# First group of a top-32 max-aggregation: its column split moved to 7168, its maxima set between other rows, the next pass started on half a chunk

## The chip, the core and the metric

The kernel runs on one core of one Trainium2 chip. The metric is device time in microseconds (us), the median of several executions, lower is better. Engines are called TensorE (PE in the rows), VectorE (DVE), ScalarE (ACT), GpSimd (POOL) and SyncE (SP). A name followed by q, as in POOLq, is that engine's sequencer.

## The reference, cut to what matters

Four graph layers over 8192 nodes with 128 features and one sparse 8192 x 8192 matrix `adj`, in which about eight entries of a row besides the diagonal are not zero.

```
h = relu(layernorm(x));  x = x + relu((inv_deg * A') @ h @ W0.T + b0)        # layer 0
h = relu(layernorm(x));  x = x + hyperbolic_mean(adj, h @ W1)                # layer 1
h = relu(layernorm(x)) @ W2.T + b2                                           # layer 2
_, topk = top_k(adj, 32);  x = x + max(h[topk], axis=1)
h = relu(layernorm(x));  x = x + expmap(relu(log(mean(adj, h)) @ W3 + b3))   # layer 3
```

Layer 2 is the one that matters here. For each row it takes the elementwise maximum of the rows of `h` at the columns of the row's 32 greatest entries. Only about eight of these are nonzero; the rest are the first zero columns, so they are covered by a running maximum over the first 64 rows of `h` (the "prefix").

## The kernel before, in words

The 8192 rows are 64 tiles of 128 rows, 16 groups of four tiles, and eight spans of two groups (`NSG = 8`). There are three passes over the matrix, all on TensorE.

1. **First pass** (to 1470 us): `adj` is read, transposed, stored transposed in memory (`adj_turned`) and multiplied for layer 0. VectorE finds each row's nonzero columns (`pick`), whose numbers go into lists.
2. **Second pass** (to 2411 us): layer 1, one span after another (`turned_pass` on TensorE, line 752). When a span's sums are there, VectorE and ScalarE work out its rows of layer 1 and then of `h` in `l1_rows`, a chain of short steps in which VectorE asks ScalarE for a root, a logarithm or a square and waits. In the code each such wait is a `yield`, and the places are numbered from 1 on: 7 stands behind line 1792, 8 behind 1796, 11 behind 1810, 12 behind 1814. The span's rows of `h` are then stored into the table `h_table` in memory (line 1040, semaphore `table_stored[s]`).
3. **Third pass** (from 2536 us, line 784): layer 3, 16 chunks of four tiles of columns. Chunk c needs the finished `x` of its four tiles, hence layer 2's maxima of group c, and each chunk is multiplied into all eight spans. Two sets of PSUM banks are used in turn, and VectorE takes the sums out (`add_sums`).

**The gathers.** Rows of `h_table` are fetched by index: one indirect DMA of GpSimd (line 508) fetches 128 rows, one for each partition. The lists of a group are its "own" lists, a fixed number of places for each of its four tiles, and a "pool" list shared by the four tiles, of which only as many gathers run as the fullest partition of the group needs, rounded up to one of a few branches (`NEAR_CUTS` = 5, 6, 8, 12; `FAR_CUTS` = 12, 14, 17, 22). Ahead of every second gather stands a short `memset` (line 519) that waits for the one before it. Each group has two lists, near and far columns. For groups 1 to 15 near means the first 2048 columns, gathered during the second pass (`near_group`), and far the rest, gathered in the third.

**Group 0** is needed first and is cut the other way round. Its far list holds columns 0 to 6143 (`LATE = 6` spans), is gathered from `early_table` while the last spans are still being worked on, with six own rows a tile (`FAR_OWN`), and is reduced in `early_group`. Its near list holds columns 6144 to 8191 and the prefix row, is gathered when the last span is stored, and is reduced in `late_tile`, which also adds to `x`.

**Order around the change.** All engines run in program order. GpSimd: near gathers of group 15; wait for table rows 2 to 5; early own gathers; early pool gathers; wait for table rows 6 and 7; late gathers; far gathers of groups 1, 2, ... VectorE: `l1_rows(7)`; `early_group`, whose end stages the far list of group 1 (`stage_list(17)`, which releases GpSimd's far gathers); `merge_base` of the last four groups (line 1647); four `late_tile`s with line 1735 between; far rows of group 1; `add_sums` of chunk 0 with the `far_tile`s of group 1 between (lines 1691, 1695, 1703). Staging group 1's list overwrites the index tile and the masks of group 0's far list, so it has to follow the last use of these.

Of the kernel before, what the change touches and what calls it, by code (L numbers as in the profile page):

```python
# [4 lines left out]
P = 128  # L5
TPG = 4
GROUP = TPG * P
PIECE = 512
# [3 lines left out]
NEAR = 4  # L12
ROUNDS_ALL = TOPK // 8
NEAR_OWN, NEAR_POOL = 3, 12
FAR_OWN, FAR_POOL = 6, 22
NEAR_CUTS = [5, 6, 8, NEAR_POOL]
# [4 lines left out]
CT = 4  # L21
# [54 lines left out]
def build(nc, x, adj, alpha, w0, b0, w1, w2, b2, w3, b3, out):  # L76
# [14 lines left out]
    LATE = 6  # L91
# [28 lines left out]
    with ctx:  # L120
# [33 lines left out]
        idx_own = [sb(f"idx_own{i}", [P, TPG * FAR_OWN], u32) for i in range(2)]  # L154
# [31 lines left out]
        idle_end = sb("idle_end", [P, 384], u8)  # L186
# [16 lines left out]
        early_own, early_pool = slots(28, OWN_F), slots(6, FAR_POOL)  # L203
# [6 lines left out]
        late_own, late_pool = late_slots(0, OWN_N), late_slots(OWN_N, NEAR_POOL)  # L210
        late_kept = late_slots(OWN_N + NEAR_POOL, NEAR_POOL)
# [5 lines left out]
        extra = slots(0, TOPK)  # L217
        pfx = D[:, 71 * P:72 * P].rearrange("p (k f) -> p k f", f=PREFIX)
# [251 lines left out]
        def _(pool):  # L470
# [42 lines left out]
            RESTS_N, RESTS_F = rests(0, OWN_N + NEAR_POOL), rests(0, OWN_F + FAR_POOL)  # L513
            NO_REST = None

            def rest(so_far, held):
                pool.wait_ge(rested, so_far + (rests(0, held) + 1))
                pool.sem_inc(carrier["pool"], 1)
                pool.memset(idle_end[:, :], 0).then_inc(rested, 1)  # L519
# [47 lines left out]
            pool.memset(idle_end[:, :], 0).then_inc(rested, 1)  # L567
# [8 lines left out]
            for s in range(SGG, LATE):  # L576
# [6 lines left out]
                         NEAR_RESTS, OWN_F)  # L583
# [17 lines left out]
            pool_gathers(late_pool, table, idx_pool[0], n, NEAR_CUTS, late_gathered, NO_REST, OWN_N)  # L601

            with pool.Fori(0, (NG - 2) // 2) as i:
                for k in range(2):
                    n = pool.value_load(CTL[0:1, 1, bass.ds(i * 2 + (k + 1), 1)], min_val=1, max_val=FAR_POOL)
                    far_gathers(k + 1, n, i * 2 + (NG + k + 2), i * 2 + (k + 2),
                                i * (2 * RESTS_F) + ((k + 1) * RESTS_F + NEAR_RESTS))
            n = pool.value_load(CTL[0:1, 1, NG - 1:NG], min_val=1, max_val=FAR_POOL)
            far_gathers(NG - 1, n, 2 * NG, NG, (NG - 1) * RESTS_F + NEAR_RESTS)

        @block.tensor
        def _(pe):
# [165 lines left out]
            def span_half(i, j, par, h, kk):  # L778
                slot = 2 * h + kk
                pe.wait_ge(piece_loaded[slot], i * (16 * NSG) + j * 16 + (par * 8 * NSG + loaded(PIECES_L1)))  # L780
                for b in range(2):
                    jj = 2 * kk + b
                    for r in range(TSG):
                        last = nc.tensor.matmul(acc(h, r), block_of(slot, b, r), Hc[par][:, jj, :],  # L784
                                                start=(jj == 0 and opens(r)), stop=(jj == CT - 1 and closes(r)))
                last.then_inc(piece_multiplied, 1)

            def chunk_spans(i, par):
                pe.wait_ge(tiles_made, i * (2 * CT) + (par + 1) * CT)
                pe.sem_inc(carrier["pe"], 1)  # L790
                with pe.Fori(0, NSG // 2) as j:
                    for h in range(2):
                        pe.wait_ge(sums_added, i * (2 * NSG) + j * 2 + (par * NSG + h + 1))
                        for kk in range(2):
                            span_half(i, j, par, h, kk)

            def chunk_products():
                with pe.Fori(0, CHUNKS // 2 - 1) as i:
                    for par in range(2):
                        chunk_spans(i, par)  # L800
                chunk_spans(CHUNKS // 2 - 1, 0)
# [26 lines left out]
            def last_chunk():  # L828
                i, par = CHUNKS // 2 - 1, 1
                pe.wait_ge(tiles_made, CHUNKS * CT)  # L830
                for s in range(NSG):
                    pe.wait_ge(sums_added, (CHUNKS - 1) * NSG + s + 1)
                    for kk in range(2):
                        span_half(i, s // 2, par, s % 2, kk)
# [345 lines left out]
        def _(dve):  # L1180
# [89 lines left out]
            def pick(g):  # L1270
# [4 lines left out]
                near, far = (slice(0, NEAR), slice(NEAR, NPC)) if g else (slice(NPC - NEAR, NPC), slice(0, NPC - NEAR))  # L1275
                parts = ((near, 0, NEAR_OWN), (far, 8, FAR_OWN))
# [59 lines left out]
                pk.mark(v.tensor_scalar(sp[:, 10, :], s4[:, 9, :], -float(NEAR_OWN), 0.0, ALU.add, ALU.max))  # L1336
# [28 lines left out]
                for into, (_, to, count) in zip((IDXN[:, ts, 1:], IDXF[:, ts, :]), parts):  # L1365
# [169 lines left out]
            def stage_list(q):  # L1535
# [9 lines left out]
                mark(v.tensor_copy(idx_own[par][:, 0:held], own.rearrange("p t k -> p (t k)")))  # L1545
# [60 lines left out]
            def early_group():  # L1606
                n = dve.value_load(CTL[0:1, 1, 0:1], min_val=1, max_val=FAR_POOL)
                dve.wait_ge(table_stored[0], 16)
                dve.wait_ge(head_stored, 16)
                dve.wait_ge(early_own_gathered, 16 * OWN_F)  # L1610
                dve.sem_inc(carrier["dve"], 1)
                for r in range(TPG):
                    own = early_own[:, r * FAR_OWN:(r + 1) * FAR_OWN, :]
                    link(v.tensor_reduce(gmax, own.rearrange("p k f -> p f k"), AX.X, ALU.max))
                    link(v.scalar_tensor_tensor(AGG[:, r, :], AGG[:, r, :], OWNM[:, r:r + 1], gmax, ALU.add, ALU.max))
# [479 lines left out]
```

## Time and profile before

| | |
|---|---|
| median of 3 executions | 3620.86 us (3619.2 to 3623.95) |
| the profiled execution: its own time, its span | 3622.68 us, 3620.9 us |
| mean granted TensorE clock in it | 0.969 of full speed |
| busy share of the span | TensorE 92%, VectorE 70%, GpSimd 69%, ScalarE 44% |

The span runs from the first to the last instruction; 1.8 us of the profiled time lie around it. All times of rows below are counted from the span's start. TensorE is busy nearly throughout except between the second and the third pass.

### The profile page before, as it was taken

The page shows a single profiled execution, that of the slowest core. Times are in us where ns is not written, and L with a number is a line of the kernel's source. Part 1 is how long each engine was busy: PE and PEld are TensorE (multiplying, and loading weights), DVE is VectorE, ACT ScalarE, POOL GpSimd, SP SyncE. Part 2 cuts the span into 40 slices and gives each one's busy share as a digit, 9 for nine tenths or more (in the row PEclk, how much of TensorE's full clock was granted, in tenths as well). Part 3 has the DMA queues.
Part 4 walks back from the last instruction along what each step waited for, and adds up shares of the span by engine and source line. Part 5 has one row for each costly group of instructions (what it writes and reads, how often), then busy time and mean ns, then how long its engine had stood idle before and what let it go on. Part 6 is the DMA issues. An engine that isn't in the chain of part 4 may idle for free.

```text
span 3620.9 us, 77053 instructions
## 1 busy us (share of the span) xinstructions
PE 3338.5 (92%) x29444; PEld 3316.9 (92%) x29444; DVE 2551.1 (70%) x5491; ACT 1607.9 (44%) x3554; POOL 2505.2 (69%) x2509
## 2 busy tenths in 40 slices
PE   6999999999999999999999999960899998999894
PEld 6999999999999999999999999960899998999894
DVE  6688888888888888530147656557787877878767
ACT  5777887887887887331222212222111111212124
POOL 3999998998998998200087666755787778778400
PEclk9999999999999999999999999985999999999997
DMA  6999999999999999888899999961788998889781
GB/s 211 393 397 389 387 379 367 385 382 361 390 382 367 388 386 365 312 292 293 289 342 331 327 329 333 329 233 39 268 306 303 321 323 305 296 310 337 269 291 57
DMA packets 401362, 1155.53 MB, mean 319 GB/s; under 512 B 36717, under 2 KB 56110, under 8 KB 401006
## 3 DMA queue, kind: packets, MB, share of 16 engines
q1 hardware_dynamic: 360096, 1082.21, 82.2%
q0 software_dynamic: 31360, 64.29, 5.8%
q10 hardware_dynamic: 9550, 4.69, 0.4%
q8 instruction: 174, 2.85, 0.3%
q14 instruction: 182, 1.49, 0.1%
HBM read 874.19 MB, written 276.86 MB: 318 GB/s over the span
## 4 chain that ended last, share of the span: by engine, by line
PE 65%; DVE 13%; POOL 12%; issue 5%; DMA 2%; ACT 2%; POOLq 0%; DVEq 0%; ACTq 0%; SPq 0%
PE psU L668 21%; PE psT L752 19%; PE psT L656 10%; POOL D L508 7%; PE psU L752 6%; PE psT L784 6%; POOL idle_end L519 2%; PE psU L784 2%; DVE agg L1695 2%; POOL ATS L508 2%; DMA adj_turned<-ATS 2%; DVE D L1482 1%; DVE HT L1691 1%; DVE W L1695 1%; DVE GR L1854 1%
## 5 line engine op out<-in xcount | busy, mean ns | idle before, releaser
L500 POOL TENSOR_TENSOR D<-D,iota 128x512 f32<-128x512 f32 x1024 | 1311.3, 1313 | 105.1 <-ACT D L911 83.9
L668 PE MATMUL psU<-HB,ATS 128*128 128x129 f32 x8192 | 1005.9, 276 | 18.7 <-ACT ATS L904 15.8
L668 PEld LDWEIGHTS psU<-HB,ATS 128*128 128x128 f32 x8192 | 957.0, 192 | 27.8 <-ACT ATS L904 19.9
L784 PE MATMUL psT<-ATS,PIECES 128*128 128x129 f32 x6144 | 787.3, 279 | 140.1 <-ACT ATS L1070 74.0
L784 PEld LDWEIGHTS psT<-ATS,PIECES 128*128 128x128 f32 x6144 | 741.4, 195 | 145.5 <-issue 113.4
L1482 DVE MAX8 D<-D 128x8 f32<-128x512 f32 x1024 | 643.0, 683 | 238.8 <-POOL D L500 231.0
L752 PE MATMUL psT<-GR,PIECES 128*128 128x129 f32 x6144 | 769.9, 275 | 1.1 <-issue 1.1
L508 POOL DMA_INDIRECT D<-h_table,idx_own x624 | 630.5, 1010 | 149.1 <-issue 101.4
L752 PEld LDWEIGHTS psT<-GR,PIECES 128*128 128x128 f32 x6144 | 727.2, 192 | 1.3 <-issue 1.3
L904 ACT ACTIVATE ATS<-psT 128x512 f32<-128x512 f32 x1024 | 555.7, 596 | 255.9 <-PE psT L656 208.5
L911 ACT ACTIVATE D<-PIECES 128x1024 f32<-128x1024 f32 x512 | 543.8, 1062 | 31.7 <-DVE D L1482 31.7
L656 PE MATMUL psT<-ident,PIECES 128*128 128x128 f32 x4096 | 531.9, 273 | 0.0
L656 PEld LDWEIGHTS psT<-ident,PIECES 128*128 128x128 f32 x4096 | 466.1, 142 | 0.1
L784 PE MATMUL psU<-ATS,PIECES 128*128 128x129 f32 x2048 | 315.8, 277 | 0.0
L752 PE MATMUL psU<-GR,PIECES 128*128 128x129 f32 x2048 | 312.3, 275 | 0.0
L519 POOL MEMSET idle_end<- 128x384 uint8 x485 | 211.2, 435 | 141.9 <-DVEq L60 99.6
L784 PEld LDWEIGHTS psU<-ATS,PIECES 128*128 128x128 f32 x2048 | 273.7, 194 | 0.0
L752 PEld LDWEIGHTS psU<-GR,PIECES 128*128 128x128 f32 x2048 | 269.8, 192 | 0.0
L1054 ACT ACTIVATE junk_rows<-X 128x128 f32<-128x128 f32 x64 | 19.8, 310 | 528.6 <-DVE X L1728 473.9
L508 POOL DMA_INDIRECT D<-h_table,idx_pool x215 | 210.8, 981 | 49.6 <-issue 34.6
L1854 DVE TENSOR_TENSOR GR<-psT,GR 128x387 f32<-128x387 f32 x240 | 122.5, 552 | 125.5 <-PE psU L784 117.0
L1695 DVE TENSOR_REDUCE agg<-HT 128x128 f32<-128x896 f32 (+2 forms) x120 | 187.5, 1562 | 4.1
(411 smaller groups left out, 2739.1 us busy)
## 6 DMA issues: line engine op xcount, KB each, us to landing
PIECES<-adj_turned SPq DMA_DIRECT2D x512, 1024.0 KB
PIECES<-in_adj SPq DMA_DIRECT2D x256, 1024.0 KB
adj_turned<-ATS SPq DMA_DIRECT2D x512, 512.0 KB, 7.7
D<-h_table,idx_own POOLq DMA_INDIRECT x624
h_table<-HB ACTq DMA_DIRECT2D x8, 512.0 KB, 6.6
D<-h_table,idx_pool POOLq DMA_INDIRECT x215, 2.5
out_x<-X SPq DMA_DIRECT2D x3, 1024.0 KB, 5.1
ATS<-h_table,idx_pool POOLq DMA_INDIRECT x117
```

Source lines behind the costliest of these rows:

```text
L500: pool.tensor_tensor(key, key, iota[:, :], ALU.mult).then_inc(keyed, 1)
L508: pool.indirect_dma_start(slot, None, rows, bass.IndirectOffsetOnAxis(ap=index, axis=0)).then_inc(done, inc)
L519: pool.memset(idle_end[:, :], 0).then_inc(rested, 1)
L656: last = nc.tensor.transpose(psT[h][:, b * GROUP + r * P:b * GROUP + (r + 1) * P], pieces[n % SLOTS][:, r, x0:x0 + P], ident[:, :])
L668: last = nc.tensor.matmul(sum4(r), AT[K % NAT][:, b * GROUP + r * P:b * GROUP + (r + 1) * P], HB[:, j, :], start=(j == 0 and r % 2 == 0), ...
L752: last = nc.tensor.matmul(acc(s % 2, r), block_of(q % SLOTS, b, r), GR[:, j, :], start=(j == 0 and opens(r)), stop=(j == NT - 1 and closes ...
L784: last = nc.tensor.matmul(acc(h, r), block_of(slot, b, r), Hc[par][:, jj, :], start=(jj == 0 and opens(r)), stop=(jj == CT - 1 and closes(r)))
L904: nc.scalar.activation(AT[K % NAT][:, half], psT[K % 2][:, half], ACT.Copy).then_inc(pair_copied, 1)
L911: nc.scalar.activation(KEY[n % NKEY][:, rows, :], pieces[n % SLOTS][:, rows, :], ACT.Sign)\
L1482: last = v.max(cand[g % 2][:, c, r, :], KEY[n % NKEY][:, r, :])
L1695: v.tensor_reduce(part_max[k], kept[:, 0:size, :].rearrange("p k f -> p f k"), AX.X, ALU.max)\
L1854: last = v.tensor_tensor(sums, acc_rows(m % 2, n), sums, ALU.add)
```

## The change

The split of group 0 moves from column 6144 to 7168 (`LATE` 6 to 7). Its far list now covers seven spans and takes the prefix row with it: 4 x 7 = 28 own gathers instead of 24. Its near list covers one span with two own rows a tile (`LATE_OWN`): 8 own gathers instead of 16. GpSimd waits for table rows 2 to 6 instead of 2 to 5 before the early gathers. `early_group` is taken apart into `early_own_row` and `early_pool_row`, and of its pieces some are put at the numbered waits of `l1_rows(7)`: own rows 0 to 2 at 7, own row 3 at 8, the merges of groups 12 and 13 at 11, pool row 0 at 12. Pool rows 1 to 3, the merges of groups 14 and 15 and the staging follow behind. The own rows of `late_tile` become two pairwise maxima instead of a reduction. In the third pass, chunk 0's first two spans are begun when two of the chunk's four tiles are made. The tile of the `memset` moves into `D`, at the same size.

```diff
-    LATE = 6
+    LATE = 7
+    LATE_PIECES = (NSG - LATE) * SGW // PIECE
...
+        OWN_E, OWN_L = TPG * (1 + FAR_OWN), TPG * LATE_OWN
+        early_own, early_pool = slots(28, OWN_E), slots(6, FAR_POOL)
...
+                split = NEAR if g else NPC - LATE_PIECES
+                near, far = slice(0, split), slice(split, NPC)
+                if g == 0:
+                    near, far = far, near
+                near_own_count = NEAR_OWN if g else LATE_OWN
...
+            def first_chunk():
+                pe.wait_ge(tiles_made, CT // 2)
+                pe.wait_ge(sums_added, 1)
+                span_half(0, 0, 0, 0, 0).then_inc(piece_multiplied, 1)
+                pe.wait_ge(sums_added, 2)
+                span_half(0, 0, 0, 1, 0)
+                pe.wait_ge(tiles_made, CT)
+                span_half(0, 0, 0, 0, 1).then_inc(piece_multiplied, 2)
+                span_half(0, 0, 0, 1, 1).then_inc(piece_multiplied, 1)
+                for s in range(2, NSG):
+                    pe.wait_ge(sums_added, s + 1)
+                    for kk in range(2):
+                        span_half(0, s // 2, 0, s % 2, kk).then_inc(piece_multiplied, 1)
...
+            def early_own_row(r):
+                if r == 0:
+                    dve.wait_ge(table_stored[0], 16)
+                    dve.wait_ge(head_stored, 16)
+                    dve.wait_ge(early_own_gathered, 16 * OWN_E)
+                    dve.sem_inc(carrier["dve"], 1)
+                own = early_own[:, r * (1 + FAR_OWN):(r + 1) * (1 + FAR_OWN), :]
+                link(v.tensor_reduce(gmax, own.rearrange("p k f -> p f k"), AX.X, ALU.max))
+                link(v.scalar_tensor_tensor(AGG[:, r, :], AGG[:, r, :], OWNM[:, r:r + 1], gmax, ALU.add, ALU.max))
+
+            def early_pool_row(r):
+                if r == 0:
+                    dve.wait_ge(early_pool_gathered, 16 * FAR_POOL)
+                    dve.sem_inc(carrier["dve"], 1)
                 n = dve.value_load(CTL[0:1, 1, 0:1], min_val=1, max_val=FAR_POOL)
...
+                parts_max(r, n, FAR_CUTS, early_pool, early_kept, keep[1][:, r, :], AGG[:, r, :],
+                          NEARS + r * (TURNS // 2), NEARS + r * TURNS)
+                dve.wait_ge(pool_reduced, NEARS + (r + 1) * TURNS)
...
-                own = late_own[:, r * (1 + NEAR_OWN):(r + 1) * (1 + NEAR_OWN), :]
-                link(v.tensor_reduce(gmax, own.rearrange("p k f -> p f k"), AX.X, ALU.max))
-                link(v.tensor_tensor(AGG[:, r, :], AGG[:, r, :], gmax, ALU.max))
+                for k in range(LATE_OWN):
+                    link(v.tensor_tensor(AGG[:, r, :], AGG[:, r, :], late_own[:, r * LATE_OWN + k, :], ALU.max))
...
+            def beside_last_rows(at):
+                if at == 7:
+                    for r in range(3):
+                        early_own_row(r)
+                if at == 8:
+                    early_own_row(3)
+                if at == 11:
+                    for g in range(SGG * (LATE - 1), SGG * LATE):
+                        merge_base(g)
+                if at == 12:
+                    early_pool_row(0)
...
-                    if s == NSG - 1:
-                        early_group()
...
+                early_pool_row(1)
+                for g in range(SGG * LATE, NG):
+                    merge_base(g)
+                for r in range(2, TPG):
+                    early_pool_row(r)
+                stage_list(NG + 1)
                 dve.sem_inc(far_pool_free, 2)
```

GpSimd, ahead of the early own gathers; line 578 before and 582 after is the register load that stands behind the waits for the table. Before:

```order
L578 TENSOR_LOAD CTL [waits table_stored4,table_stored5,table_stored3,table_stored2]
L578 ISA x2
L519 MEMSET idle_end 128x384 [waits idx_staged,rested]
L508 DMA D<-h_table,idx_own 128x128 x2
L519 MEMSET idle_end 128x384 [waits rested]
```

and with the change:

```order
L582 TENSOR_LOAD CTL [waits table_stored5,table_stored4,table_stored6,table_stored3,table_stored2]
L582 ISA x2
L523 MEMSET D 128x384 [waits idx_staged,rested]
L511 DMA D<-h_table,idx_own 128x128 x2
L523 MEMSET D 128x384 [waits rested]
```

The row of the load has gained `table_stored6`, and 28 own gathers follow it instead of 24.

VectorE, in `l1_rows(7)` between lines 1792 and 1803 of before, which are 1823 and 1834 after. Before:

```order
L1792 TENSOR_TENSOR sm<-sm 128x8 [waits dve_step]
L1796 TENSOR_SCALAR sm<-sm 128x8 [waits dve_step,from_act]
L1803 RECIPROCAL sm<-sm 128x8 [waits dve_step,from_act]
L1804 TENSOR_TENSOR sm<-sm 128x8 [waits dve_step]
L1805 TENSOR_TENSOR HB<-HB,sm 128x8x128 [waits dve_step]
```

and with the change:

```order
L1823 TENSOR_TENSOR sm<-sm 128x8 [waits dve_step]
L1644 TENSOR_REDUCE agg<-D 128x128 [waits dve_step,early_own_gathered,table_stored0,head_stored]
L1645 SCALAR_TENSOR_TENSOR HB<-HB,OWNM,agg 128x128 [waits dve_step]
L1644 TENSOR_REDUCE agg<-D 128x128 [waits dve_step]
L1645 SCALAR_TENSOR_TENSOR HB<-HB,OWNM,agg 128x128 [waits dve_step]
L1644 TENSOR_REDUCE agg<-D 128x128 [waits dve_step]
L1645 SCALAR_TENSOR_TENSOR HB<-HB,OWNM,agg 128x128 [waits dve_step]
L1827 TENSOR_SCALAR sm<-sm 128x8 [waits from_act,dve_step]
L1644 TENSOR_REDUCE agg<-D 128x128 [waits dve_step]
L1645 SCALAR_TENSOR_TENSOR HB<-HB,OWNM,agg 128x128 [waits dve_step]
L1834 RECIPROCAL sm<-sm 128x8 [waits dve_step,from_act]
```

Four own rows now stand inside the chain of the last table rows, and the first of them brings the wait for `early_own_gathered` with it.

## Rows read from the trace of the kernel before

**Rows 1.** The chain that ended last, 2501 to 3050 us, shares by line; longest piece

```profile
by line: POOL D L508 46.8%; issue 24.9%; POOL idle_end L519 14.4%; POOL ATS L508 11.9%; DMA ATS<-h_table,idx_pool 0.8%; POOLq L605 0.7%; POOLq L518 0.6%; POOLq L540 0.2%; POOLq L517 0.2%; POOLq L603 0.1%; POOLq L555 0.1%; POOLq L559 0.0%; P
...
3049.39 4.54 DMA ATS<-h_table,idx_pool
```

**Rows 2.** TensorE's timeline: start us, length us, line, instruction, [idle before, its releaser]

```profile
2536.18 2.94 PE L784 MATMUL psT<-ATS,PIECES 128*128 128x129 f32 x12 [74.05 <-ACT ATS L1070]
```

**Rows 3.** VectorE's timeline at the third pass's start, same columns

```profile
2538.62 1.47 DVE L1678 TENSOR_REDUCE agg<-D 128x128 f32<-128x768 f32 x1 [0.71 <-DMA D<-h_table,idx_own]
...
2560.24 1.09 DVE L1691 TENSOR_TENSOR HT<-ATS,iota 128x896 f32<-128x896 f32 x1 [12.06 <-DMA ATS<-h_table,idx_pool]
```

**Rows 4.** ScalarE's timeline: table rows of spans 6 and 7 sent to memory

```profile
2397.51 0.37 ACTq L1040 DMA_DIRECT2D h_table<-HB  x1
...
2462.89 0.37 ACTq L1040 DMA_DIRECT2D h_table<-HB  x1
```

**Rows 5.** DMA issues, 2390 to 2412 us: size, us to landing

```profile
h_table<-HB ACTq DMA_DIRECT2D x1, 512.0 KB, 6.9
```

**Rows 6.** Line 1040's eight stores: time to landing

```profile
DMA to landing us min/median/max: 3.2/6.6/16.2
```

**Rows 7.** GpSimd's timeline 2369 to 2502 us

```profile
2369.58 0.42 POOL L519 MEMSET idle_end<- 128x384 uint8 x1 [11.62 <-DVEq L60]
...
2402.29 0.94 POOL L508 DMA_INDIRECT D<-h_table,idx_own  x1 [0.30 <-issue]
...
2413.87 0.42 POOL L519 MEMSET idle_end<- 128x384 uint8 x1 [10.64 <-DVEq L1602]
...
2432.60 0.94 POOL L508 DMA_INDIRECT D<-h_table,idx_pool  x1 [0.30 <-issue]
...
2468.18 0.94 POOL L508 DMA_INDIRECT GR<-h_table,idx_own  x1 [34.63 <-issue]
...
2501.24 0.42 POOL L519 MEMSET idle_end<- 128x384 uint8 x1 [1.19 <-DVEq L60]
```

**Rows 8.** The page's DMA issues: count, us to landing

```profile
D<-h_table,idx_pool POOLq DMA_INDIRECT x215, 2.5
```

**Rows 9.** VectorE's timeline: last table rows, idle before each in brackets

```profile
2432.28 0.17 DVE L1792 TENSOR_TENSOR sm<-sm 128x8 f32<-128x8 f32 x1
...
2438.56 0.17 DVE L1796 TENSOR_SCALAR sm<-sm 128x8 f32<-128x8 f32 x1 [6.11 <-ACTq L60]
...
2441.65 0.20 DVE L1803 RECIPROCAL sm<-sm 128x8 f32<-128x8 f32 x1 [2.92 <-ACT sm L866]
...
2452.53 0.20 DVE L1814 RECIPROCAL sm<-sm 128x8 f32<-128x8 f32 x1 [5.24 <-ACT sm L1027]
...
2458.55 0.69 DVE L1819 TENSOR_TENSOR HB<-psY,bias 128x512 f32<-128x512 f32 x1 [5.82 <-PE psY L721]
```

**Rows 10.** VectorE's timeline: first group's far rows, then merges and late tiles

```profile
2464.52 0.35 DVE L1615 SCALAR_TENSOR_TENSOR HB<-HB,OWNM,agg 128x128 f32<-128x128 f32 x1
...
2470.93 1.09 DVE L1691 TENSOR_TENSOR D<-D,iota 128x896 f32<-128x896 f32 x1 [0.46 <-DVE HB L1615]
...
2472.06 1.66 DVE L1695 TENSOR_REDUCE agg<-D 128x128 f32<-128x896 f32 x1
...
2498.05 0.18 DVE L1545 CAST idx_own<-IDXF 128x24 uint32<-128x24 uint16 x1 [0.22 <-DVE HB L1703]
...
2500.99 4.66 DVE L1647 SCALAR_TENSOR_TENSOR HB<-HB,OWNM,ATS 128x128 f32<-128x128 f32 x16 [0.16 <-DVE iota L1562]
...
2507.37 1.02 DVE L1633 TENSOR_REDUCE agg<-GR 128x128 f32<-128x512 f32 x1 [1.71 <-issue]
...
2513.61 1.02 DVE L1633 TENSOR_REDUCE agg<-GR 128x128 f32<-128x512 f32 x1 [0.46 <-DVE X L1641]
```

**Rows 11.** VectorE's timeline: a tile of a group with 17 shared rows

```profile
2619.05 0.83 DVE L1691 TENSOR_TENSOR HT<-D,iota 128x640 f32<-128x640 f32 x1 [1.89 <-DMA D<-h_table,idx_pool]
...
2626.90 0.29 DVE L1703 TENSOR_TENSOR agg<-agg,HB 128x128 f32<-128x128 f32 x1
```

More of the change, by code:

```diff
@@ L153, in build @@
         POOLF = sb("POOLF", [P, NG, FAR_POOL], u16)
-        idx_own = [sb(f"idx_own{i}", [P, TPG * FAR_OWN], u32) for i in range(2)]
+        idx_own = [sb(f"idx_own{i}", [P, TPG * (1 + FAR_OWN)], u32) for i in range(2)]
         idx_pool = [sb(f"idx_pool{i}", [P, FAR_POOL], u32) for i in range(2)]
@@ L217, in build @@
         extra = slots(0, TOPK)
+        idle = D[:, 70 * P:70 * P + 96].bitcast(u8)
         pfx = D[:, 71 * P:72 * P].rearrange("p (k f) -> p k f", f=PREFIX)
@@ L518, in rest @@
                 pool.sem_inc(carrier["pool"], 1)
-                pool.memset(idle_end[:, :], 0).then_inc(rested, 1)
+                pool.memset(idle, 0).then_inc(rested, 1)
             def own_gathers(ring, rows, index, done, so_far):
@@ L566, in _ @@
             pool.wait_ge(head_stored, 16)
-            pool.memset(idle_end[:, :], 0).then_inc(rested, 1)
+            pool.memset(idle, 0).then_inc(rested, 1)
             with pool.Fori(0, (NG - 2) // 2) as i:
@@ L600, in _ @@
             own_gathers(late_own, table, idx_own[0], late_gathered, NO_REST)
-            pool_gathers(late_pool, table, idx_pool[0], n, NEAR_CUTS, late_gathered, NO_REST, OWN_N)
+            pool_gathers(late_pool, table, idx_pool[0], n, NEAR_CUTS, late_gathered, NO_REST, OWN_L)
             with pool.Fori(0, (NG - 2) // 2) as i:
@@ L783, in span_half @@
                     for r in range(TSG):
[L784 removed]
+                        last = nc.tensor.matmul(acc(h, r), block_of(slot, b, r), Hc[par % 2][:, jj, :],
                                                 start=(jj == 0 and opens(r)), stop=(jj == CT - 1 and closes(r)))
[L786 removed]
+                return last
             def chunk_spans(i, par):
@@ L1274, in pick @@
                 base = basep if g < NG - 1 else cbase
-                near, far = (slice(0, NEAR), slice(NEAR, NPC)) if g else (slice(NPC - NEAR, NPC), slice(0, NPC - NEAR))
-                parts = ((near, 0, NEAR_OWN), (far, 8, FAR_OWN))
+                split = NEAR if g else NPC - LATE_PIECES
[3 more added lines that the diff above has]
+                near_own_count = NEAR_OWN if g else LATE_OWN
+                parts = ((near, 0, near_own_count), (far, 8, FAR_OWN))
                 kn = keys[:, near, :, :].rearrange("p c r e -> p (c r e)")
@@ L1364, in pick @@
                                                ALU.is_gt, ALU.max))
-                for into, (_, to, count) in zip((IDXN[:, ts, 1:], IDXF[:, ts, :]), parts):
+                for into, (_, to, count) in zip((IDXN[:, ts, 1:1 + near_own_count], IDXF[:, ts, :]), parts):
                     pk.mark(v.tensor_tensor(into, topd[:, :, to:to + count],
@@ L1544, in stage_list @@
                 key, o1, o2, o3, at_row, empty = [over[:, k, 0:count] for k in range(6)]
-                mark(v.tensor_copy(idx_own[par][:, 0:held], own.rearrange("p t k -> p (t k)")))
+                if q == NG - 1:
+                    early = idx_own[par][:, 0:OWN_E].rearrange("p (t k) -> p t k", t=TPG)
+                    mark(v.tensor_copy(early[:, :, 0:1], IDXN[:, ts, 0:1]))
+                    mark(v.tensor_copy(early[:, :, 1:], own))
+                elif q == NG:
+                    mark(v.tensor_copy(idx_own[par][:, 0:OWN_L].rearrange("p (t k) -> p t k", t=TPG),
+                                       own[:, :, 1:1 + LATE_OWN]))
+                else:
+                    mark(v.tensor_copy(idx_own[par][:, 0:held], own.rearrange("p t k -> p (t k)")))
                 link(v.tensor_copy(key, pooled))
```

48 lines of the change are left out of this document (18 added, 30 removed).

## Prediction

> **What bounds the kernel now.** I read the chain that ended last first, then the waits where the chain changes engine, then the order of instructions in the 130 us between the second pass and the third.
>
> From 2501 us to 3050 us the chain is GpSimd's alone [rows 1]: its gathers of line 508, the short memsets between them, and its own issue time add up to almost all of that stretch, until at 3049 the landing of the last gather of a group releases VectorE. No other engine's work stands in it. So in the third pass the far gathers, one group after another, are the clock, and the time at which they may begin decides the end. Before the change that is 2501.24 [rows 7]: GpSimd waited 1.19 us for VectorE's staging of group 1's list. The 74 us that TensorE idles before its first product at 2536.18 [rows 2] look like the larger prize, but VectorE waits 12.06 us for group 1's gathers at 2560.24 [rows 3], and TensorE, with only two sets of banks, can't go beyond the spans that VectorE takes out behind that wait.
>
> The price of the change is thus how it moves the staging of group 1's list, at the end of a chain on VectorE: last table rows, far rows of group 0, staging.
>
> **The change, step by step.**
>
> *The early own gathers begin later.* GpSimd now waits for the table rows of span 6 too. Their store is issued at 2397.51 [rows 4] and lands 6.9 us later [rows 5], at 2404.4. Behind it GpSimd loads a register; from the last store at 2462.89 to the first late gather at 2468.18 [rows 4, 7] are 5.3 us with a landing of at least 3.2 [rows 6], so this costs 0 to 2.1; I take 0.8. Start: 2405.2, against 2369.58 before [rows 7].
>
> The Trainium skill, "DMA: Bandwidth & Descriptors", section on the anatomy of one DMA, gives about 2.0 us plus the bytes over 436 GB/s: for 512 KB an estimate of 3.2 us instead of 6.9, by which everything below would be 3.7 us less. The row is this very store under this load, and it goes into the sum; the shortest of the eight stores [rows 6] gives the same lower end from the trace.
>
> *They last longer.* 24 own gathers took from 2369.58 to 2402.29 + 0.94, 2.80 us a pair. 28 take 39.3 us, to 2444.5; the last begins 1 us before and lands 2.5 us after its start [rows 8], at 2446.0.
>
> *VectorE waits at place 7.* It gets there at 2432.45 [rows 9] and now finds the wait for the own gathers: 13.6 us. Behind it stand all remaining steps of the last table rows, and ScalarE and TensorE, which answer them. Then three own rows, each a reduction of 7 x 128 (1.66) and a line 1615 (0.35) [rows 10] with two gaps of 0.03: 6.2 us. Line 1796 starts at 2452.2 instead of 2438.56: **+13.6**. The 6.11 us of idle time [rows 9] that were to cover the rows lie within the wait and cover nothing.
>
> *Own row 3 at 8 and the merges at 11* cost nothing: 2.05 us under the 2.92 of waiting for ScalarE ahead of line 1803, and half of line 1647's 4.66, 2.3 us, under the 5.24 ahead of line 1814 [rows 9, 10]. Without that cover they would cost 4.4.
>
> *Pool row 0 at 12.* The matrix of the reference gives, for 0 to 7167, at most 16 shared entries in a partition (14 for 0 to 6143, where the trace shows 14 gathers), hence the branch of 17. GpSimd's 14 took 2413.87 to 2432.60 + 0.94, 1.40 each [rows 7], so 17 take 23.8 us behind the own ones, and the last lands at 2470. VectorE arrives at 2452.73 + 13.6 = 2466.3 and waits 3.7. A tile with 17 takes three parts instead of two, 2619.05 to 2627.19, 8.14 us [rows 11], plus some 0.5 ahead of it, as 0.46 before [rows 10]: done at 2478.6. Line 1819 would otherwise have run at 2458.55 + 13.6 = 2472.2; **+6.4** more. TensorE's second product then waits only for its bank, for which I give back 0.5 (an estimate). The last store is at 2462.89 + 19.5 = **2482.4**.
>
> *What is left behind the table rows.* Before, from the store at 2462.89: own rows to 2470.93, pool rows to 2498.05, staging to 2500.83 [rows 10]: 37.9 us. After: three pool rows of 8.14 and a gap with a register load, 0.5 to 1.3, taken as 0.7 (26.5), the merges of groups 14 and 15 (2.5), staging (2.9): 31.9. **-6.0.**
>
> Far gathers of group 1 begin at 2501.24 + 19.5 - 6.0 = 2514.7: **+13.5**. GpSimd is free by then: last store plus 5.3 is 2487.7, and 13 late gathers (8 own, and a branch of 5 for at most 4 shared entries) at 1.4 end at 2506.
>
> *Late tiles and the third pass's start.* Late tiles begin 1.7 us behind the merges before [rows 10], and behind staging now: 2516.0. A tile took 6.24 (2507.37 to 2513.61). Two maxima of 0.29 (as line 1703 [rows 11]) instead of 1.02 + 0.29 save 0.7; three shared rows fewer, 0.13 each for the sum and 0.21 for the maximum by the slopes between sizes [rows 10, 11], save 1.0: 4.5 us a tile. The second tile's scale (line 1735) follows the third late tile in VectorE's order, so TensorE starts at about 2530, 6 us earlier than now. It gains nothing: span 2 needs span 0's sums, which VectorE takes out behind group 1's own rows (their landing at 2538.6 [rows 3] becomes 2552), and span 3 needs what follows far tile 4 (2560.24 becomes 2573.7).
>
> *The rest*: the near lists of groups 1 to 15, the memset's place and the sizes in group 0's `pick` change by at most a VectorE instruction or two of 0.2 us, under waits. Zero.
>
> The sum: the profiled execution's 3622.68 + 13.5 = 3636.2; it lies 1.8 above the median, 3620.86, so I forecast **3634.4** for a median.
>
> **Bounds.** Landing at 3.2 instead of 6.9: -3.7; at 16.2, the longest of the eight: +9.3. Register load: -0.8 to +1.3. Gaps: -0.6 to +1.8. GpSimd's gathers beside a working VectorE: group 1's 24 took 2501.24 to 2538.62, 37.4 us with landing, against 35.2 in the early list: +2.2 or nothing. The Trainium skill, "SBUF — State Buffer", on who interferes with whom, says that some VectorE operations lock GpSimd out of a shared port pair and so hold up its descriptors, which speaks against work set beside gathers; the 2.2 is the most that the rows allow it. The likeliest case alone: 3629 to 3641.
>
> **Rivals.**
> 1. *The own rows are there when VectorE comes to place 7* (not slower). Then place 7 costs nothing, pool row 0 finds its gathers (2413.87 + 23.8 + 1.1 = 2439) and exceeds its 5.82 us of cover by 2.8; with -6.0 behind it the far gathers come 3.2 earlier: **3617.7**. It decides if the own gathers begin by 2391.7, 12.7 us ahead of the landing above. For it: before, they were done by 2405. Against it: `table_stored6` in GpSimd's order. Chance 0.08.
> 2. *The lateness is absorbed*: between the waits at 2560 and at 3049 [rows 1, 3] VectorE has its gathers in stock, and if half or more of the 13.5 us came out of that stock, the end would move by 0 to 6.8: **3621 to 3628**. Against it: the chain never leaves GpSimd in that time, so it has nothing to catch up from, and VectorE's and TensorE's side is 13.5 late as well through far tile 4. Chance 0.09.
> 3. *The store of span 6 lands late*, up to 16.2 us, since its DMA engines also carry the second pass: **up to 3643.7**. The 6.9 of this store before [rows 5] speaks against it. Chance 0.06.
>
> My forecast has 0.77. A difference of 0.2%, 7.2 us, is about what a measurement of this kernel can tell from none. Slower by more (above 3628.1): the forecast nearly whole and rival 3, 0.82. Within: rivals 1 and 2 for the most part and the forecast's lowest end, 0.14. Faster (below 3613.6) would need rival 1 with TensorE's earlier start carried through besides, 0.04. Range 3624 to 3643: it leaves out rival 1, part of rival 2 and the last of rival 3.
>
> **What the profile after would show.** Right: VectorE's line 1644 at about 2446 with some 13 us of idle time before it, released by gathers; line 1827 near 2452; line 1850's sum (line 1819 before) near 2479; the last store near 2482; group 1's first far memset near 2515; TensorE's first line 789 product near 2530, and a new idle time in front of its third and fourth span; the chain still on GpSimd to about 3063. Wrong: line 1644 at 2432 without a wait, a first far memset at or before 2501, or a chain that from 2540 on stands on TensorE.

## The result: slower by 0.43%, as forecast

| | before | after |
|---|---|---|
| median of the runs, us | 3619.97 (3619.2 to 3623.95, 6 runs) | 3636.36 (3633.46 to 3637.43, 6 runs) |
| profiled execution, us | 3622.68 | 3637.18 |
| first memset of the third pass on GpSimd, us | 2501.24 [rows 7] | 2514.59 |

The ratio is 1.0043, with a 95% interval of 1.003 to 1.0056. The forecast was 3634.4, with a range of 3624 to 3643.

VectorE after the change, in the last table rows and behind them (the columns are those of [rows 9]; lines 1827, 1834, 1845 and 1850 are what 1796, 1803, 1814 and 1819 were):

```profile
2429.80 0.17 DVE L1823 TENSOR_TENSOR sm<-sm 128x8 f32<-128x8 f32 x1
2443.98 1.66 DVE L1644 TENSOR_REDUCE agg<-D 128x128 f32<-128x896 f32 x1 [14.01 <-DMA D<-h_table,idx_own]
...
2450.22 0.40 DVE L1827 TENSOR_SCALAR sm<-sm 128x8 f32<-128x8 f32 x1
...
2453.17 0.20 DVE L1834 RECIPROCAL sm<-sm 128x8 f32<-128x8 f32 x1 [0.36 <-ACT sm L885]
...
2464.12 0.20 DVE L1845 RECIPROCAL sm<-sm 128x8 f32<-128x8 f32 x1 [2.85 <-ACT sm L1046]
2469.61 0.83 DVE L1722 TENSOR_TENSOR D<-D,iota 128x640 f32<-128x640 f32 x1 [5.29 <-issue]
...
2477.79 0.69 DVE L1850 TENSOR_TENSOR HB<-psY,bias 128x512 f32<-128x512 f32 x1
2480.71 0.69 DVE L1850 TENSOR_TENSOR HB<-psY,bias 128x512 f32<-128x512 f32 x1 [2.23 <-PE psY L726]
2482.19 0.83 DVE L1722 TENSOR_TENSOR D<-D,iota 128x640 f32<-128x640 f32 x1 [0.78 <-issue]
...
2490.34 2.31 DVE L1678 SCALAR_TENSOR_TENSOR HB<-HB,OWNM,ATS 128x128 f32<-128x128 f32 x8
2493.81 0.90 DVE L1722 TENSOR_TENSOR D<-D,iota 128x640 f32<-128x640 f32 x1 [1.16 <-issue]
...
2503.15 0.82 DVE L1722 TENSOR_TENSOR D<-D,iota 128x640 f32<-128x640 f32 x1 [1.25 <-issue]
...
2510.87 0.29 DVE L1734 TENSOR_TENSOR HB<-agg,HB 128x128 f32<-128x128 f32 x1
2511.50 0.18 DVE L1576 CAST idx_own<-IDXF 128x24 uint32<-128x24 uint16 x1 [0.33 <-DVE HB L1734]
...
2515.98 0.62 DVE L1665 TENSOR_TENSOR HB<-HB,GR 128x128 f32<-128x128 f32 x2 [1.79 <-issue]
```

The second row is the new wait: VectorE was done with line 1823 and stood at place 7 from 2429.97, and got its own gathers 14.01 us later. The idle times that [rows 9] shows ahead of lines 1796 and 1803 (6.11 and 2.92) are 0 and 0.36 now: ScalarE has nothing late to deliver, it is VectorE that is late. Line 1722 at 2469.61 is pool row 0, ahead of which VectorE stood idle for 5.29 us: it had to wait for the early pool gathers, which GpSimd ended at 2466.90, and then to load a register and branch. Line 1850 at 2477.79 stands behind this row, and TensorE's last table product behind line 1850.

GpSimd's timeline, and ScalarE's two stores that it waits for, in the same stretch:

```profile
2402.27 0.42 POOL L523 MEMSET D<- 128x384 uint8 x1 [46.41 <-DMA h_table<-HB]
...
2487.07 1.49 POOL L511 DMA_INDIRECT GR<-h_table,idx_own  x1 [20.17 <-issue]
...
2514.59 0.42 POOL L523 MEMSET D<- 128x384 uint8 x1 [10.56 <-DVEq L61]
```

```profile
2395.44 0.37 ACTq L1059 DMA_DIRECT2D h_table<-HB  x1
...
2481.44 0.37 ACTq L1059 DMA_DIRECT2D h_table<-HB  x1
```

The early gathers begin at 2402.27 in place of 2369.58, the last table store goes out at 2481.44 in place of 2462.89, and the third pass begins 13.35 us later. In front of it GpSimd idles 10.56 us for VectorE's list, where it waited 1.19 [rows 7].

TensorE's timeline at the begin of the third pass:

```profile
2528.38 2.95 PE L789 MATMUL psT<-ATS,PIECES 128*128 128x129 f32 x12 [47.70 <-ACT ATS L1089]
...
2561.15 2.95 PE L789 MATMUL psT<-ATS,PIECES 128*128 128x129 f32 x12 [16.74 <-DVE GR L1902]
...
2580.71 2.95 PE L789 MATMUL psT<-ATS,PIECES 128*128 128x129 f32 x12 [10.02 <-DVE GR L1902]
```

It begins 7.8 us earlier than in [rows 2], and then stands for 16.74 and 10.02 us in front of its next spans: the gain of the first row is spent again in the second and third (shown by e2, below).

### The profile page after: what moved, and what is told of

The parts are those of the page before. It is cut to its first block, busy times and chain, and to the rows that moved or that the text cites. A ratio compares the mean times of both kernels' runs of the same rounds, so it can differ in the third digit from the quotient of the medians.

```text
span 3635.4 us, 77049 instructions
## 1 busy us (share of the span) xinstructions
PE 3343.3 (92%) x29444; PEld 3322.7 (91%) x29444; DVE 2544.4 (70%) x5504; ACT 1609.1 (44%) x3554; POOL 2499.5 (69%) x2509
## 4 chain that ended last, share of the span: by engine, by line
PE 70%; DVE 19%; POOL 4%; issue 3%; ACT 1%; DMA 1%; DVEq 1%; POOLq 0%; SPq 0%; ACTq 0%
PE psU L673 20%; PE psT L757 19%; PE psT L789 10%; PE psT L661 10%; PE psU L757 6%; DVE agg L1726 4%; PE psU L789 3%; DVE HT L1722 3%; POOL D L511 3%; DVE D L1505 2%; DVE GR L1904 1%; DVE W L1726 1%; POOL D L523 1%; POOL D L503 1%; DVE agg L1731 1%
## 5 line engine op out<-in xcount | busy, mean ns | idle before, releaser
L673 PE MATMUL psU<-HB,ATS 128*128 128x129 f32 x8192 | 1005.4, 276 | 19.6 <-ACT ATS L923 16.4
L673 PEld LDWEIGHTS psU<-HB,ATS 128*128 128x128 f32 x8192 | 957.1, 192 | 27.8 <-ACT ATS L923 20.7
L523 POOL MEMSET D<- 128x384 uint8 x489 | 213.0, 436 | 178.0 <-DVEq L61 102.7
```

Source lines behind the costliest of these rows:

```text
L523: pool.memset(idle, 0).then_inc(rested, 1)
L673: last = nc.tensor.matmul(sum4(r), AT[K % NAT][:, b * GROUP + r * P:b * GROUP + (r + 1) * P], HB[:, j, :], start=(j == 0 and r % 2 == 0), ...
```

## The experiments

Each kernel ran beside the kernel before on the same chip, in three groups on three chips: e1 to e4 with a median before of 3618.99 us (25 runs), e5 to e8 with 3619.35 (25 runs), e9 to e11 with 3618.58 (16 runs). Kernels of different groups are best compared by their ratios. "Begin" is GpSimd's first memset of the third pass in the profiled execution, and "difference" is that execution's time less its begin.

| kernel | begin, us | profiled execution, us | difference | median, us | ratio to before, 95% |
|---|---|---|---|---|---|
| before | 2501.24 | 3622.68 | 1121.4 | see above | 1 |
| changed | 2514.59 | 3637.18 | 1122.6 | 3636.36 | 1.003 to 1.0056 |
| e1 all early rows behind the table | 2513.55 | 3632.35 | 1118.8 | 3627.17 | 1.0015 to 1.0034 |
| e2 first chunk whole | 2514.32 | 3634.36 | 1120.0 | 3636.29 | 1.0036 to 1.0063 |
| e3 before, waiting for row 6 | 2499.72 | 3622.14 | 1122.4 | 3618.91 | 0.9994 to 1.0012 |
| e4 split at 6144 | 2492.41 | 3607.87 | 1115.5 | 3609.29 | 0.9967 to 0.9986 |
| e5 own rows at 11 and 12 | 2507.28 | 3626.82 | 1119.5 | 3627.38 | 1.0013 to 1.0034 |
| e6 changed, loop written out | 2514.51 | 3631.34 | 1116.8 | 3631.34 | 1.0025 to 1.0053 |
| e7 e4, loop written out | 2491.88 | 3612.97 | 1121.1 | 3611.10 | 0.997 to 0.9988 |
| e8 before, loop written out | 2497.67 | 3618.07 | 1120.4 | 3616.31 | 0.9985 to 1.0003 |
| e9 early rows not late | 2497.99 | 3613.41 | 1115.4 | 3616.36 | 0.9988 to 1.0006 |
| e10 list ahead of the pool rows | 2482.77 | 3601.67 | 1118.9 | 3604.09 | 0.9948 to 0.9975 |
| e11 e1, loop written out | 2509.99 | 3627.09 | 1117.1 | 3627.91 | 1.0017 to 1.0041 |

The difference is the main reading: over begins from 2482.77 to 2514.59 us, 31.8 us apart, what follows the begin took 1115.4 to 1122.6 us in every kernel. Begin and end move together; what is left is a scatter of some 4 us to either side.

### Is it the wait? (e9)

```diff
-    early_table = table[0:HEAD + LATE * SGW, :]
+    early_table = x[0:HEAD + LATE * SGW, :]
...
-            for s in range(SGG, LATE):
+            for s in range(SGG, LATE - 1):
                 pool.wait_ge(table_stored[s], 16)
...
-            for s in range(LATE, NSG):
+            for s in range(LATE - 1, NSG):
                 pool.wait_ge(table_stored[s], 16)
```

> The changed kernel as it is, but its early gathers read rows of the input x, which is in HBM from the start, and not of the table, so GpSimd need not wait for the store of table row 6 ahead of them (the maxima of the first group are then over other rows than the reference's; all else is computed and placed as in the changed kernel). This takes away the lateness alone. Theory (the 14.0 us that VectorE waits at place 7 pass whole to the end): no wait at place 7, every later table row and store 14 us earlier, the third pass's first pause at 2500 to 2502 in place of 2514.6, and the time 3620 to 3625. Rival A (VectorE has slack behind place 7 that would take the wait up): 2510 to 2515 and 3632 to 3637. Rival B (the rows' own work, not the wait, is the cost): the wait goes and the first pause stays within 4 us of 2514.6.

VectorE's and GpSimd's rows:

```profile
2431.79 1.68 DVE L1644 TENSOR_REDUCE agg<-D 128x128 f32<-128x896 f32 x1 [0.36 <-DVE sm L1823]
...
2438.08 0.17 DVE L1827 TENSOR_SCALAR sm<-sm 128x8 f32<-128x8 f32 x1
...
2453.33 0.82 DVE L1722 TENSOR_TENSOR D<-D,iota 128x640 f32<-128x640 f32 x1 [1.38 <-issue]
```

```profile
2497.99 0.42 POOL L523 MEMSET D<- 128x384 uint8 x1 [9.79 <-DVEq L61]
```

The wait is gone, line 1827 runs where line 1796 ran before the change (2438.56), the third pass begins 16.6 us earlier than in the changed kernel, and the median falls by 20.0 us (the ratio to before from 1.0043 to 0.9997). Both lie below the ranges expected (2500 to 2502, 3620 to 3625), since lateness cost more than the 14.0 us of the one wait: pool row 0 stands 1.38 us there and not 5.29, and 16.6 is near the 17.9 that the two waits make. Rivals A and B fall. With the lateness away, the rest of the change is worth nothing that can be measured: 3616.36 against 3618.58, interval 0.9988 to 1.0006. This is also the world of the prediction's rival 1, which has the own rows in time, a begin 3.2 us earlier than before (2498.0) and 3617.7 us: the same sum with the lateness taken out came true too.

### Is it the later gathers themselves? (e3)

```diff
-            for s in range(SGG, LATE):
+            for s in range(SGG, LATE + 1):
                 pool.wait_ge(table_stored[s], 16)
...
-            for s in range(LATE, NSG):
+            for s in range(LATE + 1, NSG):
                 pool.wait_ge(table_stored[s], 16)
```

This is the kernel before, with the wait for table row 6 ahead of the early gathers alone.

> The kernel before with one more wait: GpSimd waits for the table rows of span 6 ahead of the early own gathers, nothing else is changed (24 own and 14 pool gathers, group 0's far rows behind the last table rows). My theory: the early lists land near 2459, before VectorE asks for them at 2463, so the end does not move: within 1 us of before. Rival (the later begin of the early gathers is a cost wherever their rows are reduced): 5 us or more slower than before.

```profile
2406.56 0.42 POOL L519 MEMSET idle_end<- 128x384 uint8 x1 [50.56 <-DMA h_table<-HB]
...
2499.72 0.42 POOL L519 MEMSET idle_end<- 128x384 uint8 x1 [1.19 <-DVEq L60]
```

```profile
2461.54 1.45 DVE L1614 TENSOR_REDUCE agg<-D 128x128 f32<-128x768 f32 x1 [0.18 <-issue]
...
2469.43 1.09 DVE L1691 TENSOR_TENSOR D<-D,iota 128x896 f32<-128x896 f32 x1 [0.46 <-DVE HB L1615]
```

The early gathers begin 37 us later and nothing happens to the end: VectorE's own and pool rows (lines 1614 and 1691) stand behind the table rows and find their data there without a wait. Late data alone cost nothing; late data with the table rows queued behind them cost the 14.01 us of the wait and what followed from it (e9).

### Where else can the rows stand? (e1, e5)

e1 moves all eight early rows behind the table:

```diff
-                if at == 7:
-                    for r in range(3):
-                        early_own_row(r)
-                if at == 8:
-                    early_own_row(3)
...
-                if at == 12:
-                    early_pool_row(0)
...
-                early_pool_row(1)
+                for r in range(TPG):
+                    early_own_row(r)
+                for r in range(TPG):
+                    early_pool_row(r)
...
-                for r in range(2, TPG):
-                    early_pool_row(r)
```

> The changed kernel with all eight pieces of group 0's far list (four own rows, four pool rows) taken out of the last table rows and put behind them, as one block ahead of the merges of groups 14 and 15. My theory: the wait of 14 us at place 7 goes and the last store is back at 2463, but VectorE then does uncovered what was covered, and the early lists are no sooner there: own rows 8.3, four pool rows of 9.3 in three parts, merges 2.5 and staging 2.9 give a first far memset near 2514 again; time within 2 us of the changed kernel, 3634 to 3638. Rival (the wait at place 7 is itself the loss): some 13 us faster than the changed kernel, about 3623.

e5 puts own rows 0 and 1 at place 11 and rows 2 and 3 at place 12, the pool rows behind the table, and the merges of 14 and 15 behind the staging:

```diff
-                if at == 7:
-                    for r in range(3):
-                        early_own_row(r)
-                if at == 8:
-                    early_own_row(3)
...
+                    for r in range(2):
+                        early_own_row(r)
                 if at == 12:
-                    early_pool_row(0)
+                    for r in range(2, TPG):
+                        early_own_row(r)
...
-                early_pool_row(1)
+                for r in range(TPG):
+                    early_pool_row(r)
+                stage_list(NG + 1)
...
```

> The changed kernel with its own rows 0 and 1 behind the merges of place 11 and rows 2 and 3 at place 12, all four pool rows behind the last table row, and the merges of segments 14 and 15 behind the staging of the next list. Theory (the wait of place 7 and the rows that then stand behind the table hold GpSimd's third pass back): the own gathers have landed at about 2444, VectorE reaches place 11 at about 2441 to 2444 without the 14.0 us wait, so at most 3 us are waited; the first pool row begins at 2465 to 2468, the list is staged at 2508, GpSimd's first third-pass pause is at 2506 to 2510, five to eight us before the changed kernel's 2514.6, and the time is 3626 to 3631. Rival (the rows have no free place anywhere at this split, so that whatever is moved comes back at the end, as when all of them stood behind): 2513 to 2515 and 3627 to 3637.

```profile
2445.61 1.68 DVE L1644 TENSOR_REDUCE agg<-D 128x128 f32<-128x896 f32 x1 [0.17 <-DVE HB L1678]
...
2467.78 0.82 DVE L1722 TENSOR_TENSOR D<-D,iota 128x640 f32<-128x640 f32 x1 [7.71 <-issue]
```

e5 came out as the theory said: own rows at 2445.61 without a wait, the first pool row at 2467.78 (after 7.71 us of standing for its gathers), begin at 2507.28, 3627.38 us. e1 began at 2513.55, as expected, but its median was 9.2 us below the changed kernel's, between the theory and the rival (and as far below e2's, which ran beside it on the same chip). Its profiled execution is the slowest of its ten runs, and the lateness was there before the rows that were moved, as the first early memset of e1 shows beside that of e11, which has the same order:

```profile
2404.60 0.42 POOL L523 MEMSET D<- 128x384 uint8 x1 [46.78 <-DMA h_table<-HB]
```

```profile
2400.21 0.42 POOL L523 MEMSET D<- 128x384 uint8 x1 [46.24 <-DMA h_table<-HB]
```

So a begin has a scatter of some 4 us that comes from the second pass. The rest was left to the next runs.

### Are GpSimd's pauses in the loop part of it? (e6, e7, e8, e11)

In the third pass GpSimd's loop holds two groups, and after every second group stood a pause that nothing in the profile ends; of the changed kernel:

```profile
2635.12 0.42 POOL L523 MEMSET D<- 128x384 uint8 x1 [7.65 <-issue]
```

Five such pauses add up to 30.5 us before the change and 27.8 after. In [rows 1] they are part of the 24.9% that the profile calls issue and that the prediction took for GpSimd's own issue time. Four kernels write the loop out, with no other edit (cut here to its first lines):

```diff
-            with pool.Fori(0, (NG - 2) // 2) as i:
+            for i in range((NG - 2) // 2):
                 for k in range(2):
-                    n = pool.value_load(CTL[0:1, 1, bass.ds(i * 2 + (k + 1), 1)], min_val=1, max_val=FAR_POOL)
+                    g = i * 2 + (k + 1)
+                    n = pool.value_load(CTL[0:1, 1, g:g + 1], min_val=1, max_val=FAR_POOL)
...
```

> The changed kernel with GpSimd's loop over pairs of third-pass groups written out (seven copies, no jump back). Theory: the pauses of 3 to 8 us that GpSimd shows after every second group, ended by nothing that the profile shows, are the jump back of that loop; written out they fall to the 0.3 us that stand between other gathers, the last gather is issued some 10 to 25 us earlier, until VectorE's freeing of buffers paces it instead, and the time is 3612 to 3627. Rival: the pauses belong to the start of a group (its count is read from the list there) or to the queue, and stay: 3633 to 3638.

> The kernel before with GpSimd's third-pass loop written out. Theory: its five pauses of 4.3 to 7.9 us go, and the time falls by 10 to 25 us, to 3595 to 3610; the changed kernel stays 12 to 16 us behind it when both are written out, since the difference between them is the first third-pass gather (2499.7 against 2514.6) and not the loop. Rival (the two differ by how the loop's code happens to lie, not by the beginning of the third pass): the difference falls below 6 us.

> The changed kernel with its split at 6144 (as in the run before) and GpSimd's third-pass loop written out. Its pauses were only 1.5 to 2.9 us, so there is less to win. Theory: 3598 to 3607, from 3609.3. Rival: pauses stay or VectorE paces it: 3607 to 3612.

> The kernel with all early rows behind the table, with GpSimd's third-pass loop written out, to see why its median (3627.2) was 9 us below the changed kernel's although its third pass began at the same time in the profiled run (2513.6 against 2514.6). Theory (the loop's pauses of 2 to 8 us differ from kernel to kernel and from run to run): written out, the two are alike, 3629 to 3633, as the changed kernel was (3631.3). Rival (the order of the rows itself is worth something behind the begin of the third pass): 3618 to 3625.

The pauses go with the jump back: written out, none of them is left. But the medians moved by -5.0 us (changed), -3.0 (before), +1.8 (e4) and +0.7 (e1), not by 10 to 25, and the ratios to the kernel before by 0.0006 at most, which their intervals can't tell from none. The theory had the cause and not the worth: e8 missed its range, e6 and e11 lie between theory and rival, and e7 lies where its rival has it. GpSimd's waits from the begin of the third pass to 3400 us show where the time went, of the kernel before and of the same with the loop written out:

```profile
POOL idle_end L519 <- issue: 30.5, 5, 7.9
```

```profile
POOL idle_end L519 <- DVEq L60: 40.1, 6, 11.8
```

The pauses' 30.5 us came back as waiting for VectorE's lists, which was 9.2 us in the same view before and is 40.1 now: without the pauses GpSimd gets ahead, and is then held at VectorE's pace. Between the two written-out kernels the changed one is still 15.0 us behind (3631.34 against 3616.31), with begins 16.8 us apart: as expected, the difference between before and after is the begin and not the loop. With all rows behind, written out, the begin is 2509.99 and the time 3627.91: 4.5 and 3.4 us below the changed kernel written out. That would leave 3.4 of e1's 9.2 us to the order of the rows and the rest to the changed kernel's pauses, but the intervals of e6 and e11 overlap, so the division isn't shown. What the 9.2 us are made of stays open.

### Does TensorE's earlier start buy anything? (e2)

```diff
-                first_chunk()
...
-                    for par in range(1, 3):
+                    for par in range(2):
...
+                chunk_spans(CHUNKS // 2 - 1, 0)
```

> The changed kernel with the third pass begun on four of four tiles again. My theory: TensorE's start some 6 to 8 us earlier buys nothing, since it then waits in front of span 2 and span 3 for VectorE; same time within 1 us. Rival (TensorE's start counts): 6 to 8 us slower than the changed kernel.

```profile
2535.93 2.94 PE L789 MATMUL psT<-ATS,PIECES 128*128 128x129 f32 x12 [55.55 <-ACT ATS L1089]
...
2561.67 2.94 PE L789 MATMUL psT<-ATS,PIECES 128*128 128x129 f32 x12 [8.60 <-DVE GR L1902]
```

TensorE began at 2535.93, 7.55 us later than in the changed kernel, with the third pass at the same begin (2514.32), and reached its third span at the same time (2561.67 against 2561.15), since it waited 8.60 us there and not 16.74. The median was 3636.29 against 3636.36. The early start buys nothing that can be measured.

### What the split is worth without the wait (e4, e10)

e4 is the changed kernel with its split back at 6144 and the places kept:

```diff
-LATE_OWN = 2
+LATE_OWN = 3
...
-    LATE = 7
+    LATE, PLACED = 6, 7
...
-                    for g in range(SGG * (LATE - 1), SGG * LATE):
+                    for g in range(SGG * (PLACED - 1), SGG * PLACED):
...
```

> The changed kernel with the split of group 0 back at column 6144 (28 early own gathers, 14 early pool gathers, 12 late own and 8 late pool gathers) and everything else as changed, the rows at the same places. My theory: the early own gathers begin near 2370 again, place 7 finds its rows, pool row 0 exceeds its cover by about 1.3; staging ends near 2492, GpSimd ends its 20 late gathers near 2496, so the first far memset is near 2496.5, 4.7 us earlier than before: about 3615, faster than before and 21 us faster than the changed kernel. Rival (the later start of the third pass on TensorE is what counts): TensorE starts near 2517, 19 us earlier than before, and the time is about 3601. Rival (moving rows into the table rows is the loss): slower than before.

e10 is e5 with the next list staged ahead of the pool rows; for that the pool rows get masks and scratch of their own:

```diff
-        keep = [later(TPG * FAR_POOL).rearrange("p (r k) -> p r k", r=TPG) for _ in range(2)]
+        keep = [later(TPG * FAR_POOL).rearrange("p (r k) -> p r k", r=TPG) for _ in range(3)]
...
-        early_kept = slots(56, NEAR_POOL)
+        early_kept = slots(28, NEAR_POOL)
...
+                dve.wait_ge(early_pool_gathered, 16 * FAR_POOL)
+                stage_list(NG + 1)
                 for r in range(TPG):
                     early_pool_row(r)
-                stage_list(NG + 1)
...
```

> The kernel of own rows at places 11 and 12 with two things more: the next group's list is staged ahead of the four pool rows and not behind them, and the pool rows take their masks and their scratch from places that the staging and the third pass's first gathers do not write. Theory (at the split of 7168 only the order on VectorE holds GpSimd back): the list is staged at about 2465, GpSimd goes from its 14 late gathers (from about 2467) straight into the third pass, whose first pause is at 2484 to 2488, five to eight us before the split at 6144 (2492.4) and 20 us before the own rows at 11 and 12 (2507.3); the time is 3600 to 3607. Rival (VectorE, with the pool rows and the late tiles behind, or TensorE's begin then holds the third pass): the first pause is there but the time is 3610 to 3620.

```profile
2428.50 1.68 DVE L1644 TENSOR_REDUCE agg<-D 128x128 f32<-128x896 f32 x1 [0.36 <-DVE sm L1823]
```

```profile
2491.47 0.94 POOL L511 DMA_INDIRECT GR<-h_table,idx_pool  x1 [0.30 <-issue]
2492.41 0.43 POOL L523 MEMSET D<- 128x384 uint8 x1
```

e4 is faster than both kernels: its own rows find their data at place 7 (2428.50, without a wait), and GpSimd goes from the last late gather into the third pass. It came out 4 us earlier in the begin and some 6 us faster than the theory had it (2496.5 and 3615); its early gathers began 4.2 us earlier than those of the kernel before. Its rivals fall: TensorE's start at 2511.76 did not bring the 3601 us of the first, and it isn't slower than before. Its begin is set by 20 late gathers behind the last table store. e10 has 13 of these (14 in the expectation was one too many), and GpSimd's rows are:

```profile
2481.31 1.47 POOL L511 DMA_INDIRECT GR<-h_table,idx_pool  x1 [0.30 <-issue]
2482.77 0.44 POOL L523 MEMSET D<- 128x384 uint8 x1
2483.38 1.67 POOL L511 DMA_INDIRECT D<-h_table,idx_own  x1 [0.16 <-POOL D L523]
```

No wait stands between the late gathers and the third pass, and 3604.09 us is the fastest of all: 0.39% below the kernel before, 32 us below the changed one. Its begin lies a little below the range expected, its time within. Here the split at 7168 pays: seven late gathers fewer, and a begin 9.64 us ahead of e4's. VectorE's staging stands 7.42 us at the landing of the early pool gathers, and does so without harm, since GpSimd is still at its late gathers:

```profile
2467.46 0.24 DVE L1577 CAST idx_own<-IDXF 128x24 uint32<-128x24 uint16 x1 [7.42 <-DMA D<-h_table,idx_pool]
```

## Why the prediction was right, step by step

| step | forecast | measured |
|---|---|---|
| early own gathers begin behind the row 6 store | +7.7 us behind its issue | 2395.44 to 2402.27: +6.8 |
| their duration, with the landing | 40.8 | 2402.27 to 2443.98: 41.7 |
| wait at place 7 | 13.6 | 14.01 |
| idle time ahead of pool row 0 | 3.7 for its gathers and 0.5 = 4.2 | 5.29 |
| last table store | 2482.4 | 2481.44 |
| begin of the third pass | 2514.7 | 2514.59 |
| TensorE's first product | 2530 | 2528.38 |
| profiled execution | 3636.2 | 3637.18 |

The table's part of this execution ran 2.07 us earlier than before (the row 6 store at 2395.44 against 2397.51 [rows 4]), so the agreement of the begin to 0.1 us is luck: against that store the begin moved by 15.4 us, not 13.5. The terms that were too small are the gaps ahead of the pool rows: pool row 0 stood 1.1 us longer than forecast, and the three rows behind the table took 27.3 us with their gaps (2481.40 to 2511.16, less the merges between them), not 26.5. These two make the 1.9 us. The medians lie 16.4 us apart against 13.5; the interval runs from 10.9 to 20.3, so no cause can be given for that difference.

Two steps were as forecast. Own row 3 and the merges at 11 are covered: from line 1827 to line 1834 are 2.95 us, with own row 3 between them, where [rows 9] has 3.09 without it, and ScalarE still ends a wait of 2.85 us behind the merges, ahead of line 1845. TensorE's early start is worth nothing that can be measured (e2). That the near lists cost nothing was not run alone; e9 shows only that all that is left of the change without the lateness comes out even.

One step failed without harm: the chain was to stay on GpSimd to about 3063. Its shares after the change, 2520 to 3400 us:

```profile
by line: PE psT L789 32.2%; DVE agg L1726 13.7%; DVE HT L1722 11.5%; PE psU L789 10.5%; issue 7.1%; POOL D L511 6.2%; DVE GR L1904 4.5%; DVE W L1726 4.1%; DVE agg L1731 2.1%; POOL D L523 1.9%; POOL ATS L511 1.4%; DVEq L1750 1.3%; DVE agg L1
```

```profile
2626.52 4.51 DMA D<-h_table,idx_pool
```

It leaves GpSimd at 2631, with the landing of group 2's pool gathers, and in e4, e5 and e9 it leaves at 2611 to 2625. In the kernel before, in e1 and in e10 it stays there to some 3030 to 3059. GpSimd on one side, VectorE and TensorE on the other run level through the third pass, and which of them the chain names differs between kernels. Rival 2 failed: what follows the begin took 1122.6 us against 1121.4, so nothing was caught up. The likely reason, which no run tests by itself, is that there was no stock on either side, since both begin with the gathers of group 1. Rivals 1 and 3 did not occur: the wait was there, and the store landed in 6.0 us, nearer to the 6.9 of [rows 5] than to the 3.2 that the prediction worked out by the Trainium skill, "DMA: Bandwidth & Descriptors". The section cited there treats transfers that GpSimd issues, and this one is issued by ScalarE. Gathers beside a working VectorE were to cost up to 2.2 us; here the 28 own ones took 0.9 us longer than forecast, with their landing.

## What to carry to other kernels

Work that is put into an engine's idle times has to find its data there: what stands in order on that engine waits with it, so compare the landing of the data with the time of the place, and move the place (e5) or the data (e4) before the work. Then look at what the next stage really waits for: here it was a 3 us list behind 37 us of other rows, and the list alone, put first, was worth 23 us (e5 to e10). A pause on the engine that the chain names may be worth little: here 30.5 us of pauses went and no kernel's time moved clear of noise, since another chain was as long.

## What was not expected of the hardware

The jump back of GpSimd's loop showed pauses of 1.5 to 7.9 us, different at every turn and in every kernel (30.5 us over five turns before, 27.8 after; 1.5 to 2.9 each in e4); with the loop written out seven times there were none. The Trainium skill, "Runtime: NRT & Kernel Launch", in its section on instruction fetch, says that a taken branch whose target is not at hand stalls the engine until it is fetched; the runs agree as far as the pauses go with the jump, and show besides how little they were worth here. The time that VectorE spends ahead of a pool row, with nothing in the profile that ends it, was forecast at 0.7 us and measured at 0.78, 1.16 and 1.25 for the three behind the table.
